# The first four heads' operands laid into rows by products with zeros and ones, and divisions on three engines, in a fused attention and FFN block

## Chip, cores and metric

The kernel runs on one core of one Trainium2 chip. The metric is the device time of one launch in microseconds; lower is better. TensorE (PE) does the products, VectorE (DVE) and ScalarE (ACT) read PSUM, GpSimd (POOL) does elementwise work on SBUF, and SyncE (SP) issues nearly all DMAs, in program order.

## The reference, cut to what matters

Four batches of 1024 tokens, 16 heads of 8 values, with a three-value cross product term in the scores:

```
q, k, v = split(x @ Wq.T + bq), split(x @ Wk.T + bk), split(x @ Wv.T + bv)     # x: (4, 1024, 128)
cross_kv = cross(k @ Wks.T + bks, v @ Wvs.T + bvs)
scores = (q @ k.T + (q @ Wqs.T + bqs) @ cross_kv.T) * temp
out = softmax(scores) @ v
x = layernorm(x + out @ Wo.T + bo)
x = layernorm(x + relu(x @ W1 + b1) @ W2 + b2)
```

The products of the cross term are folded into the keys: `wqs_s` turns `cross` into an addend of k, `bqs_s` into one bias per head and key ("kb").

## The kernel before

**Operands.** Scores are computed in bf16, with q, k and kb each divided into three bf16 parts that add up to the f32 value (a cast, a difference, a cast, a difference: "a division"). For each head the parts are laid under each other as rows of `q_op` and `k_op`: 48 rows of products of q and k parts (8 values times 6 slots; the slots say which part of q meets which part of k), 3 rows of kb parts against rows of ones, and 3 rows of ones against the parts of the row maximum. Two heads share a slot of 128 rows, at rows 0 and 64; four heads are a group; q comes in two halves of 512 queries. A unit is one half of the queries with one group: unit 0 is group 0 with the first half, unit 1 group 1, unit 4 group 0 with the second half.

**How rows are laid.** A value's parts lie in other partitions than its rows, so they go through DRAM: `store` (L1007) writes the parts of a group's 32 partitions to `stacked_q` and `stacked_k`, three DMAs for each; `store_kb` (L1017) writes the kb parts; `load` (L1030) fetches rows into `q_op` and `k_op` with four DMAs, after the semaphore of the group's store; `load_kb` (L1040) fetches the kb rows with two.

**Order.** Each engine runs its own program, written from the same list of steps. `PROJECT_FIRST` is the list of jobs of the opening, which every engine walks in this order and does its part of; batches 0 to 3 follow, each with 8 units. In the opening DVE does all divisions (`split_first`, L767 to L770); POOL only adds the bias to v (`stage_v`, L909). In the batches POOL does them (`split`, L882 to L885).

**The row maxima.** Before a unit's exponentials, 16 tiles of 128 queries by 1024 keys are multiplied (`max_pass`, L437, two products a tile) and reduced on DVE (L821). In the opening ten steps do two tiles each: the 16 of unit 0 and four of unit 1. After the step with the first two tiles of unit 1 come `max_split` (POOL), five products of zeros (L534), and `max_rows`: PE turns the maxima (L513), ACT copies them (L659), SP stores them to DRAM (L1045) and fetches them back as rows (L1051). Ten more products of zeros (`warm_on`) wait for ACT's copy. PE's first score product of batch 0 (L420) waits for the fetched rows. SP's part of `max_rows` stands behind all its stores and loads of the opening.

```
PROJECT_FIRST = [("q", 0), ("q", 1), ("split_first", (0, 0)), ("ac", 0), ("ac", 1), ("bd", 0),
                 ("bd", 1), ("split_first", (0, 1)), ("k", 0), ("k", 1), ("k", 2), ("k", 3), ("kbias", 0), ("split_first", (1, 0)),
                 ("split_first", (1, 1)), ("split_first", (2, 0)), ("store", 0), ("store_kb", 0), ("load", 0),
...
```

Of the kernel before, what the change touches and what calls it, by code (L numbers as in the profile page):

```python
# [6 lines left out]
F32 = mybir.dt.float32  # L7
# [6 lines left out]
HD = D // H  # L14
# [25 lines left out]
for _name, _width in (  # L40
# [7 lines left out]
COL = {"bq": 0, "bk": 1, "bv": 2, "bksAC": 3, "bvsBD": 4, "temp": 5, "sign": 6, "b1": 7}  # L48
# [13 lines left out]
    "split_first": {"split": 1, "dve_step": 3},  # L62
# [22 lines left out]
NAMES = ("score", "row", "pv", "saved", "x", "split", "stored0", "stored1", "stored2", "stored3", "kb_stored", "loaded0", "loaded1", "loaded2", "loaded3",  # L85
# [44 lines left out]
def last_tail_jobs(half):  # L130
# [12 lines left out]
PROJECT_FIRST = [("q", 0), ("q", 1), ("split_first", (0, 0)), ("ac", 0), ("ac", 1), ("bd", 0),  # L143
                 ("bd", 1), ("split_first", (0, 1)), ("k", 0), ("k", 1), ("k", 2), ("k", 3), ("kbias", 0), ("split_first", (1, 0)),
                 ("split_first", (1, 1)), ("split_first", (2, 0)), ("store", 0), ("store_kb", 0), ("load", 0),
                 ("load_kb", 0), ("store", 1), ("load", 1), ("load_kb", 1), ("store", 2), ("load", 2), ("load_kb", 2),
                 ("store", 3), ("load", 3), ("load_kb", 3), ("v", 0), ("v", 1), ("stage_v", 0), ("stage_v", 1), ("stage_v", 2),
                 ("stage_v", 3)]
# [115 lines left out]
def build(nc, x, x_t, w, out):  # L264
# [43 lines left out]
    with ExitStack() as ctx:  # L308
        def sb(name, shape, dt):
# [3 lines left out]
        wt = sb("wt", [P, W_COLS], F32)  # L313
        zeros = sb("zeros", [P, HALF], BF16)
# [14 lines left out]
        rest = sb("rest", [P, TOK], F32)  # L329
        v_next = sb("v_next", [P, TILES, D], F32)  # L330
# [40 lines left out]
             ("w_first", "w_rest", "zeros_ready", "cleared", "v_zeroed", "prepared", "score_filled", "score_read", "row_filled", "row_read",  # L371
              "pv_done", "attn_saved", "x_loaded", "parts_split", "group0_stored", "group1_stored",
# [18 lines left out]
        def by_tile(bank):  # L391
            return bank.rearrange("p (t d) -> p t d", d=D)

# [7 lines left out]
        def _(pe):  # L401
            def emit(seg):
# [55 lines left out]
                def job(kind, i):  # L458
# [24 lines left out]
                    elif kind == "k":  # L483
# [4 lines left out]
                        if seg.opening and i == 0:  # L488
# [5 lines left out]
                                         stop=True).then_inc(S["score_filled"], 1)  # L494
                    elif kind == "kbias":

# [114 lines left out]
        def _(act):  # L611
            def emit(seg):
# [5 lines left out]
                def job(kind, i):  # L618
# [19 lines left out]
                    elif kind in ("q", "k", "kbias"):  # L638
                        bank = filled((kind, i))
                        which = ("q", "k", "kbias").index(kind)  # L640
                        if i == 0:
                            wait(act, S["parts_split"], seg.base["split"])
                        if kind == "q":
                            if seg.opening and i == 0:
                                act.wait_ge(S["prepared"], 2)
                            nc.scalar.activation(half_of(val[0], i), bank[:], ACT.Identity, scale=col("temp"),
                                                 bias=bq_t[:]).then_inc(S["score_read"], 1)
                        elif kind == "k":
                            nc.scalar.activation(val[1][:, KQ * i:KQ * (i + 1)], bank[:, 0:KQ], ACT.Identity,
                                                 bias=col("bk")).then_inc(S["score_read"], 1)  # L650
                        else:
                            for half in range(2):
                                rows = slice(KB_AT * half, KB_AT * half + H)
                                last = nc.scalar.activation(val[2][rows], bank[rows, :], ACT.Identity)
                            last.then_inc(S["score_read"], 1)
                    elif kind == "max_rows":
# [47 lines left out]

            act.wait_ge(S["zeros_ready"], 1)
# [5 lines left out]
        def _(dve):  # L711
            done = [0]

            def emit(seg):
# [36 lines left out]
                def job(kind, i):  # L751
# [6 lines left out]
                    elif kind == "split_first":  # L758

                        which, half = i  # L760
                        rows = KB_ROWS if which == 2 else P
                        cols = slice(HALF * half, HALF * (half + 1))
                        v, part, r = val[which][:, cols], parts[which][:, :, cols], rest[0:rows, cols]
                        source = (("q", half), ("k", 2 * half + 1), ("kbias", 0))[which]
                        dve.wait_ge(S["score_read"], seg.after("score", source))
                        wait(dve, S["parts_split"], seg.after("split", (kind, i)) - 1)
                        then(nc.vector.tensor_copy(part[:, 0, :], v))  # L767
# [76 lines left out]
        def _(pool):  # L844
            def emit(seg):
# [24 lines left out]
                def job(kind, i):  # L870
                    if kind == "split":
# [5 lines left out]
                        for g in range(GROUPS):  # L877
# [8 lines left out]
                                                ALU.subtract).then_inc(S["parts_split"], 1)  # L886
                    elif kind == "max_split":
# [86 lines left out]
        def _(sp):  # L974
# [4 lines left out]
            def emit(seg):  # L979
                def job(kind, i):  # L980
# [10 lines left out]
                    elif kind == "store":  # L991
# [5 lines left out]
                        for op in range(2):  # L997
                            split = ("split_first", (op, 1)) if seg.opening else ("split", op)
                            sp.wait_ge(S["parts_split"], seg.after("split", split))
                            alone(sp)  # L1000
                            for n, slots in ((0, slice(0, 3)), (1, slice(3, 5)), (2, slice(5, 6))):
                                width = slots.stop - slots.start
                                if op == 0:
                                    part = parts[0][rows, n, :].unsqueeze(1).broadcast_to([GH * HD, width, TOK])
                                else:
                                    part = parts[1][rows, 0:width, :]
                                sp.dma_start(stacked[op][rows, slots, :], part).then_inc(group_stored[i], 16)  # L1007
                    elif kind == "store_kb":

                        sp.wait_ge(S["parts_split"], seg.after("split", ("split_first", (2, 0)) if seg.opening  # L1010
                                                               else ("split", 2)))
# [7 lines left out]
                    elif kind == "load":  # L1019
# [5 lines left out]
                        for j in range(2):  # L1025
                            heads = slice(GH * g + j, GH * (g + 1), 2)
                            pairs = slice(2 * g, 2 * g + 2)
                            for op, src in ((q_op, stacked[0]), (k_op, stacked[1])):
# [3 lines left out]
                                    .then_inc(group_loaded[g], 16)  # L1032
                    elif kind == "load_kb":
# [42 lines left out]
def pack(i):  # L1076
# [29 lines left out]
    put("cols", np.asarray(i["L0_ffn_b1"], f).reshape(FC, P).T, COL["b1"])  # L1106
    for name, b in (("bv_row", get("bv")), ("bo_row", get("bo")), ("b2_row", np.asarray(i["L0_ffn_b2"], f))):
# [3 lines left out]
    return w  # L1111

# [12 lines left out]
```

## Time and profile before

| what | value |
|---|---|
| median of 3 runs | 821.7 us (821.59 to 822.09) |
| the profiled execution's own time | 822.3 us |
| its span, first to last instruction | 820.5 us |
| busy share of the span: PE, DVE, ACT, POOL | 93%, 80%, 78%, 26% |
| mean granted clock of TensorE | 0.976 of 2.4 GHz |

The span leaves out 1.8 us of the execution's time that lie around it. All times below are us from the span's start. The change touches the opening, which ends where PE multiplies the first scores of batch 0; what happens there is read from the chain of waits and from the timelines of single engines, not from the shares of the whole span.

### The profile page before, as it was taken

The page shows a single profiled execution, that of the slowest core. Times are in us where ns is not written, and L with a number is a line of the kernel's source. Part 1 is how long each engine was busy: PE and PEld are TensorE (multiplying, and loading weights), DVE is VectorE, ACT ScalarE, POOL GpSimd, SP SyncE. Part 2 cuts the span into 40 slices and gives each one's busy share as a digit, 9 for nine tenths or more (in the row PEclk, how much of TensorE's full clock was granted, in tenths as well). Part 3 has the DMA queues.
Part 4 walks back from the last instruction along what each step waited for, and adds up shares of the span by engine and source line. Part 5 has one row for each costly group of instructions (what it writes and reads, how often), then busy time and mean ns, then how long its engine had stood idle before and what let it go on. Part 6 is the DMA issues. An engine that isn't in the chain of part 4 may idle for free.

```text
span 820.5 us, 14610 instructions
## 1 busy us (share of the span) xinstructions
PE 764.5 (93%) x5059; PEld 232.1 (28%) x5061; DVE 658.5 (80%) x699; ACT 641.1 (78%) x1258; POOL 215.8 (26%) x339
## 2 busy tenths in 40 slices
PE   8389999999999999999999999999999999999976
PEld 4012222332222223332232223232232223222333
DVE  8588898789889888789889888789898988898012
ACT  4005988888888998888888988888888898888851
POOL 4100121333041422524031432524031302212121
PEclk9559999999999999999999999999999999999999
DMA  3760000055032000146132000135132000100000
GB/s 112 179 148 1 3 3 4 16 105 133 18 84 44 3 2 3 29 85 144 19 92 45 4 1 3 29 83 137 28 69 43 4 1 4 29 3 3 3 26 14
DMA packets 28681, 36.00 MB, mean 44 GB/s; under 512 B 7936, under 2 KB 16896, under 8 KB 28608
## 3 DMA queue, kind: packets, MB, share of 16 engines
q1 hardware_dynamic: 28608, 35.08, 18.8%
q8 instruction: 40, 0.66, 0.4%
q14 instruction: 33, 0.27, 0.1%
HBM read 18.94 MB, written 16.12 MB: 43 GB/s over the span
## 4 chain that ended last, share of the span: by engine, by line
PE 74%; DVE 10%; ACT 9%; issue 4%; DMA 1%; SPq 0%; POOL 0%; ACTq 0%; POOLq 0%; DVEq 0%
PE pv_bank L453 28%; PE score_bank L420 26%; ACT probs L694 8%; DVE neg_max L821 6%; PE score_bank L583 4%; PE score_bank L568 4%; PE row_bank L437 3%; PE score_bank L528 2%; PE score_bank L473 2%; PE score_bank L555 1%; PE score_bank L492 1%; PE score_bank L508 1%; PE score_bank L481 1%; PE pv_bank L534 1%; PE score_bank L493 1%
## 5 line engine op out<-in xcount | busy, mean ns | idle before, releaser
L821 DVE TENSOR_REDUCE neg_max<-row_bank 128x1 f32<-128x1024 f32 x512 | 612.6, 1220 | 106.0 <-PE row_bank L437 99.2
L694 ACT ACTIVATE probs<-score_bank 128x512 f32<-128x512 f32 x1024 | 542.4, 600 | 87.8 <-PE score_bank L420 81.5
L437 PE MATMUL row_bank<-k_op,q_op 51*128 51x512 bf16 x1024 | 329.0, 393 | 24.1 <-DMA k_op<-stacked_kb 13.3
L420 PE MATMUL score_bank<-q_op,k_op 54*128 54x512 bf16 x1024 | 313.1, 383 | 18.9 <-ACT probs L694 14.8
L453 PE MATMUL pv_bank<-probs,v_cur 128*32 128x512 f32 x2048 | 273.5, 606 | 0.1
L420 PEld LDWEIGHTS score_bank<-q_op,k_op 54*128 54x128 bf16 x1024 | 70.7, 93 | 330.2 <-ACT probs L694 273.0
L437 PEld LDWEIGHTS row_bank<-k_op,q_op 51*128 51x128 bf16 x1024 | 68.3, 94 | 79.0 <-DVE neg_max L821 62.4
L895 POOL CAST max_parts<-neg_max 128x16 bf16<-128x16 f32 x32 | 6.3, 196 | 248.2 <-DVE neg_max L821 248.2
L453 PEld LDWEIGHTS pv_bank<-probs,v_cur 128*32 128x32 f32 x2048 | 40.3, 108 | 79.5 <-issue 57.1
L659 ACT ACTIVATE max_row<-pv_bank 128x128 bf16<-128x128 f32 x32 | 8.9, 277 | 42.9 <-PE pv_bank L513 40.2
L936 POOL TENSOR_TENSOR pre_ln<-y_raw,x_b 128x128 f32<-128x128 f32 x28 | 12.9, 461 | 111.4 <-ACT y_raw L675 111.4
L568 PE MATMUL score_bank<-x1T,wt 128*128 128x512 f32 x64 | 35.2, 639 | 0.0
L731 DVE BATCH_NORM_STATS2 stats<-pre_ln 128x6 f32<-128x128 f32 x64 | 16.6, 282 | 20.5 <-POOL pre_ln L936 20.5
L583 PE MATMUL score_bank<-wt,hid 128*128 128x128 f32 x224 | 32.4, 288 | 0.0
L583 PEld LDWEIGHTS score_bank<-wt,hid 128*128 128x128 f32 x224 | 27.1, 191 | 11.1 <-issue 7.9
L909 POOL TENSOR_TENSOR v_cur<-v_next,wt 128x256 f32<-128x256 f32 x16 | 12.4, 779 | 50.5 <-ACT v_next L663 33.6
L684 ACT ACTIVATE hid<-score_bank,wt 128x512 f32<-128x512 f32 x32 | 22.0, 687 | 4.3 <-PE score_bank L568 1.7
L929 POOL TENSOR_TENSOR pre_ln<-wo_raw,resid_bo 128x512 f32<-128x512 f32 x7 | 8.9, 1271 | 61.4 <-ACT wo_raw L672 47.4
L866 POOL TENSOR_SCALAR y<-pre_ln,mean_var,rstd 128x128 f32<-128x128 f32 x28 | 21.9, 794 | 1.2 <-POOL rstd L860 1.2
L866 POOL TENSOR_SCALAR x<-pre_ln,mean_var,rstd 128x128 f32<-128x128 f32 x28 | 21.9, 795 | 1.2 <-POOL rstd L860 1.2
L700 ACT ACTIVATE attn<-pv_bank 128x512 f32<-128x512 f32 x32 | 19.1, 597 | 3.0 <-PE pv_bank L453 1.3
L942 POOL TENSOR_TENSOR resid_bo<-resid_in,wt 128x512 f32<-128x512 f32 x8 | 10.2, 1273 | 41.9 <-DMA resid_in<-x 37.2
(114 smaller groups left out, 436.1 us busy)
## 6 DMA issues: line engine op xcount, KB each, us to landing
q_op<-stacked_q SPq DMA_DIRECT2D x32, 192.0 KB
k_op<-stacked_k SPq DMA_DIRECT2D x32, 192.0 KB
stacked_q<-q_parts SPq DMA_DIRECT2D x16, 192.0 KB, 3.2
stacked_k<-k_parts SPq DMA_DIRECT2D x16, 192.0 KB, 3.0
xT<-x_t SPq DMA_DIRECT2D x4, 512.0 KB, 4.2
stacked_q<-q_parts SPq DMA_DIRECT2D x16, 128.0 KB, 3.3
stacked_k<-k_parts SPq DMA_DIRECT2D x16, 128.0 KB, 3.0
resid_in<-x SPq DMA_DIRECT2D x8, 256.0 KB, 3.0
```

The lines of the kernel that those rows point to most:

```text
L420: nc.tensor.matmul(bank[:], k_op[rows, 2 * g + pair, c * P:(c + 1) * P], q_op[rows, 2 * g + pair, qh * HALF:(qh + 1) * HALF], start=True, ...
L437: mm = nc.tensor.matmul(half_of(bank, kh), q_op[r:r + KB, 2 * g + pair, q0:q0 + P], half_of(k_op[r:r + KB, 2 * g + pair], kh), start=True, ...
L453: mm = nc.tensor.matmul(pv_bank[VW * hh:VW * (hh + 1), :], v_cur[:, c, GH * g + hh, :], probs[:, c % PROBS_RING, hh, :], start=(c == 0), s ...
L473: nc.tensor.matmul(bank[0:rows, :], lhs, half_of(xT, i), start=True, stop=True).then_inc(S["score_filled"], 1)
L568: nc.tensor.matmul(bank[:], W("w1", c * P, P), x1T[:], start=True, stop=True).then_inc(S["score_filled"], 1)
L583: mm = nc.tensor.matmul(bank[:, 0:D], hid[:, c, t * P:(t + 1) * P], W("w2", c * P, P), start=(c == 0), stop=(c == FC - 1))
L684: nc.scalar.activation(hid[:, i[1], :], bank[:], ACT.Relu, bias=col("b1", i[1])).then_inc(S["score_read"], 1)
L694: nc.scalar.activation(probs[:, c % PROBS_RING, hh, :], bank[:], ACT.Exp).then_inc(S["score_read"], 1)
L700: nc.scalar.activation(attn[:, qh, g, :], pv_bank[:], ACT.Identity).then_inc(S["attn_saved"], 1)
L731: last = nc.vector.bn_stats(stats[:, t, :], pre_ln[:, t, :])
L821: nc.vector.tensor_reduce(neg_max[:, unit % 2, hh, t:t + 1], bank[:], AX_X, ALU.max, negate=True).then_inc(S["row_read"], 1)
L866: last = nc.gpsimd.tensor_scalar(to[:, t, :], pre_ln[:, t, :], mean_var[:, t, 0:1], rstd[:, t:t + 1], ALU.subtract, ALU.mult)
```

## The change

- A new input `choices` holds 24 matrices of zeros and ones (48 x 128, bf16, 288 KB together). ACT issues its load as its first instruction.
- Group 0's rows of `k_op`, and those of `q_op` for the first half, are no longer stored and loaded. `build_q` multiplies the three q parts by three choices (32 rows, one product of 512 columns per part) for each pair of heads; `build_k` does so with the three k parts (32 rows) and the three kb parts (48 rows), for each half of the keys and each pair: 6 + 24 products. ACT copies each result to its rows and adds the rows of ones by a bias column.
- The second half of group 0's q still goes through DRAM, as `store_q` (3 DMAs) and `load_q` (2), at the end of SP's opening.
- ACT writes the first part of q's first half and of k itself, as a second bf16 copy of the same bank, so `split_first` on DVE has three instructions instead of four and is left with q's first half and k. POOL divides kb and then q's second half (`split_late`, semaphore `late_split`).
- q's second half is multiplied after the `build_k` of the first key half. SP stores k before q, and waits for `late_split` ahead of q.

```
+PROJECT_FIRST = [("ac", 0), ("bd", 0), ("ac", 1), ("bd", 1), ("q", 0), ("k", 0), ("k", 1), ("kbias", 0), ("k", 2), ("k", 3),
+                 ("split_first", (0, 0)), ("split_first", (1, 0)), ("split_late", 2), ("split_first", (1, 1)),
+                 ("build_q", 0), ("build_q", 1), ("build_k", (0, 0)), ("build_k", (0, 1)), ("q", 1), ("split_late", 0),
+                 ("build_k", (1, 0)), ("build_k", (1, 1)), ("store", 1), ("store_kb", 0), ("load", 1), ("load_kb", 1),
+                 ("store", 2), ("load", 2), ("load_kb", 2), ("store", 3), ("load", 3), ("load_kb", 3), ("store_q", 0),
+                 ("load_q", 0), ("v", 0), ("v", 1), ("stage_v", 0), ("stage_v", 1), ("stage_v", 2), ("stage_v", 3)]
...
 max_pass (PE)
-                        if t == 0 and hh == 1:
+                        if seg.opening and unit == 0:
+                            if t == 0 and hh in (1, 3):
+                                wait(pe, S["score_read"], seg.after("score", ("build_k", (1, hh // 2))))
+                        elif t == 0 and hh == 1:
...
 job (PE)
+                    elif kind == "build_k":
+                        half, p = i
+                        cols = slice(half * HALF, (half + 1) * HALF)
+                        wait(pe, S["parts_split"], seg.after("split", ("split_first", (1, half))))
+                        wait(pe, S["late_split"], seg.after("late", ("split_late", 2)))
+                        bank = score_slot((kind, i))
+                        for n in range(3):
+                            nc.tensor.matmul(bank[:], choice(6 + 3 * p + n, 2 * 16), parts[1][0:2 * 16, n, cols],
+                                             start=(n == 0), stop=False)
+                        for n in range(3):
+                            mm = nc.tensor.matmul(bank[:], choice(12 + 6 * half + 3 * p + n, KB_ROWS), parts[2][:, n, :],
+                                                  start=False, stop=(n == 2))
...
 job (ACT)
+                            if seg.opening:
+                                last = nc.scalar.activation(parts[1][:, 0, cols], bank[:, 0:KQ], ACT.Identity,
+                                                            bias=col("bk"))
...
+                    elif kind == "build_k":
+                        half, p = i
+                        bank = filled((kind, i))
+                        nc.scalar.activation(half_of(k_op[:, p, :], half), bank[:], ACT.Identity,
+                                             bias=col("ones_k")).then_inc(S["score_read"], 1)
...
+            act.dma_start(choose[:], choices[:]).then_inc(S["choices_loaded"], 16)
...
 job (POOL)
+                    elif kind == "split_late":
+                        rows = KB_ROWS if i == 2 else P
+                        cols = slice(0, HALF) if i == 2 else slice(HALF, TOK)
+                        v, part, r = val[i][:, cols], parts[i][:, :, cols], rest_late[0:rows, :]
+                        pool.wait_ge(S["score_read"], seg.after("score", ("kbias", 0) if i == 2 else ("q", 1)))
...
 job (SP), store
+                        for op in (1, 0) if seg.opening else (0, 1):
+                            if seg.opening and op == 0:
+                                sp.wait_ge(S["late_split"], seg.after("late", ("split_late", 0)))
...
 job (SP)
+                    elif kind == "store_q":
+                        sp.wait_ge(S["late_split"], seg.after("late", ("split_late", 0)))
+                        alone(sp)
+                        for n, slots in enumerate(SLOTS[0]):
+                            part = parts[0][0:2 * 16, n, HALF:TOK].unsqueeze(1).broadcast_to([2 * 16, len(slots), HALF])
+                            sp.dma_start(stacked[0][0:2 * 16, slots[0]:slots[-1] + 1, HALF:TOK], part)\
+                                .then_inc(group_stored[0], 16)
+                    elif kind == "load_q":
+                        sp.wait_ge(group_stored[0], seg.after("stored0", ("store_q", 0)))
```

**PE, from the first products with x to the row maxima.** Before (`xT` is x, `w_ac` the folded weights, `cross` the cross product):

```order
L473 MATMUL score_bank<-xT,wt 128x512 x2
L473 MATMUL score_bank<-xT,w_ac 112x512 x2
L477 MATMUL row_bank<-xT,w_ac 112x512 x2
L492 MATMUL score_bank<-xT,wt 128x256
L493 MATMUL score_bank<-cross,wqs_s 128x256
...
L499 MATMUL score_bank<-cross,bqs_s 16x512 x2
L508 MATMUL score_bank<-wt,xT 128x128 x8
L437 MATMUL row_bank<-k_op,q_op 128x512 x36
```

And with the change (`choose` holds the choices; the first wait of each job is shown):

```order
L488 MATMUL score_bank<-xT,w_ac 112x512 [waits score_read,x_loaded]
L488 MATMUL score_bank<-xT,wt 128x512 [waits score_read,x_loaded]
L537 MATMUL score_bank<-cross,bqs_s 16x512 [waits score_read,row_read]
L516 MATMUL score_bank<-q_parts,choose 128x512 [waits score_read,parts_split,choices_loaded]
L526 MATMUL score_bank<-k_parts,choose 128x512 [waits score_read,late_split,parts_split]
L526 MATMUL score_bank<-k_parts,choose 128x512 x2
L529 MATMUL score_bank<-kb_parts,choose 128x512 x3
...
L488 MATMUL score_bank<-xT,wt 128x512 [waits score_read,x_loaded]
...
L546 MATMUL score_bank<-wt,xT 128x128 x3
L452 MATMUL row_bank<-k_op,q_op 128x512 [waits row_read,score_read]
```

The second product of q (the last L488) has moved from first place to behind two `build_k`, which wait for POOL's `late_split`, and v (L546) stands behind four of them.

**SP, the stores and loads of the opening** up to the row maxima, with the change (before, this stretch began with six stores, two kb stores and six loads of group 0, and nothing stood between group 3's loads and `stacked_max`):

```order
L1079 DMA stacked_k<-k_parts 32x3072 [waits cleared,parts_split]
L1079 DMA stacked_q<-q_parts 32x3x1024 [waits late_split]
L1091 DMA stacked_kb<-kb_parts 48x1x512 [waits late_split]
L1104 DMA q_op<-stacked_q 48x2x1024 [waits group1_stored]
...
L1104 DMA q_op<-stacked_q 48x2x1024 [waits group3_stored]
...
L1113 DMA stacked_q<-q_parts 32x3x512 [waits late_split]
L1113 DMA stacked_q<-q_parts 32x2x512
L1120 DMA q_op<-stacked_q 48x2x512 [waits group0_stored]
L1135 DMA stacked_max<-max_row 128x128 [waits max_copied]
```

The group stores now begin with group 1's k; its q waits for POOL's second division, and group 0's second half of q is stored and loaded last, ahead of the row maxima.

## Rows read from the trace of the kernel before

**Rows 1.** The page: granted TensorE clock in 40 slices of 20.5 us, in tenths.
```profile
PEclk9559999999999999999999999999999999999999
```
**Rows 2.** The chain that ended last, in order of time, 0 to 110 us: start, duration, what.
```profile
22.62 1.10 DVE kb_parts L770
...
27.57 4.34 DMA k_op<-stacked_kb
31.97 1.09 PE row_bank L437 x4
...
56.02 0.29 ACT max_row L659
56.33 1.45 DMA stacked_max<-max_row
...
58.06 1.54 DMA q_op<-stacked_max
59.65 0.39 PE score_bank L420
```
**Rows 3.** Timeline of SP, 0 to 110 us: start, duration, what it issues.
```profile
27.91 1.25 SPq L1007 DMA_DIRECT2D stacked_q<-q_parts  x3
29.25 1.87 SPq L1007 DMA_DIRECT2D stacked_k<-k_parts  x3
33.66 0.32 SPq L1030 DMA_DIRECT2D q_op<-stacked_q  x1
...
36.16 1.32 SPq L1007 DMA_DIRECT2D stacked_q<-q_parts  x3
...
44.35 2.55 SPq L1007 DMA_DIRECT2D stacked_q<-q_parts  x3
...
52.58 0.57 SPq L1040 DMA_DIRECT2D k_op<-stacked_kb  x2
```
**Rows 4.** Timeline of DVE, 0 to 110 us: a cast of k, a cast of kb.
```profile
17.39 0.43 DVE L767 CAST k_parts<-k_val 128x512 bf16<-128x512 f32 x1
...
19.84 0.76 DVE L767 CAST kb_parts<-kb_val 48x512 bf16<-48x512 f32 x1
```
**Rows 5.** Timeline of ACT, 0 to 110 us: reads of the weights' product, q, k, kb.
```profile
6.66 0.26 ACT L624 ACTIVATE b_ac<-score_bank,wt 112x1 f32<-112x1 f32 x1
7.38 1.64 ACT L646 ACTIVATE q_val<-score_bank,bq_t,wt 128x512 f32<-128x512 f32 x2 [0.46 <-PE score_bank L473]
...
13.17 0.47 ACT L649 ACTIVATE k_val<-score_bank,wt 128x256 f32<-128x256 f32 x1 [2.52 <-PE score_bank L493]
...
16.74 1.18 ACT L654 ACTIVATE kb_val<-score_bank 16x512 f32<-16x512 f32 x2 [0.51 <-PE score_bank L499]
```
**Rows 6.** POOL's groups by line and form, whole span: kb's cast and difference.
```profile
L883 POOL TENSOR_TENSOR rest<-kb_val,kb_parts 48x512 f32<-48x512 f32 x3 | 3.4, 1148 | 0.4
...
L882 POOL CAST kb_parts<-kb_val 48x512 bf16<-48x512 f32 x3 | 1.8, 602 | 0.0
```
**Rows 7.** Timeline of POOL, 0 to 110 us: v's staging.
```profile
19.57 3.59 POOL L909 TENSOR_TENSOR v_cur<-v_next,wt 128x256 f32<-128x256 f32 x4 [11.51 <-ACT v_next L663]
```
**Rows 8.** Timeline of PE, 0 to 110 us: f32 products, v's, and products of zeros.
```profile
8.04 1.88 PE L473 MATMUL score_bank<-xT,w_ac 128*112 128x512 f32 x4
...
16.63 2.05 PE L508 MATMUL score_bank<-wt,xT 128*128 128x128 f32 x16
...
53.83 1.91 PE L534 MATMUL pv_bank<-zeros 128*128 128x512 bf16 x4 [0.33 <-issue]
...
60.19 1.04 PE L534 MATMUL pv_bank<-zeros 128*128 128x512 bf16 x4
```
**Rows 9.** Busy time by stretch: length, PE, PEld, DVE, ACT, POOL, PEclk, DMA share, GB/s.
```profile
4.00:6.00 2.00, 2.00 (x10) 1.77 (x9) 1.89 (x3) 0.00 (x0) 2.00 (x2) 1.00 1.04 433
...
22.00:26.00 4.00, 0.00 (x0) 0.00 (x0) 1.68 (x2) 0.00 (x0) 1.16 (x2) 0.69 0.22 40
```
**Rows 10.** The same view over longer stretches: the row maxima of unit 0.
```profile
31.90:56.00 24.10, 19.69 (x46) 2.98 (x49) 21.22 (x18) 0.00 (x0) 0.84 (x4) 0.50 0.79 180
```

More of the change, by code:

```diff
@@ L61 @@
     "split": {"split": 1, "pool_step": 3},
-    "split_first": {"split": 1, "dve_step": 3},
+    "split_first": {"split": 1, "dve_step": 2},
+    "split_late": {"late": 1, "pool_step": 3},
+    "build_q": {"score": 1},
+    "build_k": {"score": 1},
+    "store_q": {"stored0": 16 * 3},
+    "load_q": {"loaded0": 16 * 2},
     "store_kb": {"kb_stored": 32},
@@ L261, in product, with build @@
         return self.base["pv"] - (-2 - n) if ("pv", (-1, TILES - 1)) in self.number else 0
-def build(nc, x, x_t, w, out):
+def build(nc, x, x_t, w, choices, out):
     opening = Segment(opening_steps())
@@ L642, in job @@
                             wait(act, S["parts_split"], seg.base["split"])
+                            wait(act, S["late_split"], seg.base["late"])
                         if kind == "q":
@@ L760, in job @@
                         which, half = i
-                        rows = KB_ROWS if which == 2 else P
                         cols = slice(HALF * half, HALF * (half + 1))
-                        v, part, r = val[which][:, cols], parts[which][:, :, cols], rest[0:rows, cols]
-                        source = (("q", half), ("k", 2 * half + 1), ("kbias", 0))[which]
+                        v, part, r = val[which][:, cols], parts[which][:, :, cols], rest[:, cols]
+                        source = (("q", half), ("k", 2 * half + 1))[which]
                         dve.wait_ge(S["score_read"], seg.after("score", source))
                         wait(dve, S["parts_split"], seg.after("split", (kind, i)) - 1)
-                        then(nc.vector.tensor_copy(part[:, 0, :], v))
                         then(nc.vector.tensor_tensor(r, v, part[:, 0, :], ALU.subtract))
@@ L996, in job @@
                         rows = slice(GH * HD * i, GH * HD * (i + 1))
[L997 to L999 removed]
+                        for op in (1, 0) if seg.opening else (0, 1):
+                            if seg.opening and op == 0:
+                                sp.wait_ge(S["late_split"], seg.after("late", ("split_late", 0)))
+                            else:
+                                sp.wait_ge(S["parts_split"], seg.after("split", ("split_first", (1, 1)) if seg.opening
+                                                                       else ("split", op)))
                             alone(sp)
@@ L1008, in job @@
                     elif kind == "store_kb":
-                        sp.wait_ge(S["parts_split"], seg.after("split", ("split_first", (2, 0)) if seg.opening
-                                                               else ("split", 2)))
+                        if seg.opening:
+                            sp.wait_ge(S["late_split"], seg.after("late", ("split_late", 2)))
+                        else:
+                            sp.wait_ge(S["parts_split"], seg.after("split", ("split", 2)))
                         alone(sp)
@@ L1111, in pack, with pack_choices @@
     return w
+def pack_choices():
+    ones = np.zeros((KB_ROWS, CHOICES, P), np.uint16)
+    for p in range(2):
+        for j in range(2):
+            h = 2 * p + j
+            for n in range(3):
+                for op in range(2):
+                    for slot in SLOTS[op][n]:
+                        for d in range(HD):
+                            ones[HD * h + d, 6 * op + 3 * p + n, 64 * j + 6 * d + slot] = 0x3F80
+                for half in range(2):
+                    ones[KB_AT * half + h, 12 + 6 * half + 3 * p + n, 64 * j + KM + n] = 0x3F80
+    return ones.reshape(KB_ROWS, CHOICES * P).view(np.float32)
 def kernel(**inputs):
```

73 lines of the change are left out of this document (56 added, 17 removed).

## The prediction

> **What bounds the kernel now.** The page comes first. Its line of granted clock [rows 1] shows TensorE at half speed in the second and third slice of 40 and nearly nowhere else, and the change edits only that part, the opening. So the question is when PE multiplies batch 0's first scores: what the opening gains or loses moves everything behind it, as nothing behind it is edited.
>
> The chain of waits in order of time says what sets that moment [rows 2]. DVE's divisions, one behind the other, end with kb's at 23.7; SP then stores kb and fetches group 0; the last kb rows land at 31.9; PE starts the maxima at 31.97; ACT copies them at 56.02, that is 24.05 later; SP stores them at 56.33 and fetches them back, and the scores start at 59.65, 3.3 behind that store's issue. I call these three lengths *maxima*, *copy* (0.3) and *round trip*.
>
> SP's own timeline is what the chain doesn't show [rows 3]. Group 1's stores begin at 27.91, group 2's at 36.16, group 3's at 44.35, and the last load's issue ends at 52.58 + 0.57 = 53.15. A group takes 8.2 to 8.8: some 3.2 for issuing stores, 2.54 until the last lands (29.25 + 1.87 = 31.12 to 33.66), 2.5 for issuing loads. SP is thus free 3.2 before the copy is done at 56.33. That is all the slack there is, and the change puts more on SP behind it.
>
> **What is removed.** Group 0's 12 group stores and loads, and its two kb loads, leave SP. The wait for DRAM from 23.7 to 31.9 leaves the path of the maxima: 8.2. DVE loses three casts of 0.43 [rows 4], all of kb's division and that of q's second half.
>
> **What is added ahead of the maxima.** ACT's reading of the weights' product ends at 6.66 + 0.26 = 6.9 [rows 5]. Behind it now stand five f32 products (1.88 for two [rows 8]): 4.7, to 11.7, where q came first before and hid that wait. ACT reads q twice (1.64 for two [rows 5]): 13.4; k 0 and k 1 twice each (0.47): 15.3; kb (1.18): 16.5, or 16.3 with the overlap of neighbours. ACT is the engine that is late there.
>
> POOL's division of kb: two casts of 0.60, two differences of 1.15 [rows 6], and three waits for its own step, 0.13 each (0.4 idle for three in the same rows): 3.9. DVE divides k at the same time. The nearest row is the other way about: with POOL staging v (19.57 to 23.16 [rows 7]) DVE's cast of kb took 0.76, against 0.43 alone [rows 4], and POOL's own four took 0.90 each. I take 4.2 (3.9 to 4.8). kb's parts are there at **20.5**. The six products of `build_q` are done by then, and DVE's k (three instructions a half) runs under POOL's work, so both cost nothing; if POOL were quick, DVE's second half of k, due near 21, would only hold the third `build_k`.
>
> The choices are loaded beside the weights. Nothing in the trace loads from two queues; between nothing and 288 KB at 433 GB/s [rows 9], 0.7, the weights' landing can slip; PE's warming products hide most of it. I take nothing and keep 0.7. The Trainium skill speaks against the change here (DMA: Bandwidth & Descriptors, "Issuing engines are not separate DMA queues"): transfers started by different engines run on the same 16 DMA engines and interleave. By it the sum would be up to 0.7 higher; no run here shows it yet.
>
> **PE from 20.5 on.** The price of the 24 `build_k` products depends on the clock. Four products of 512 columns took 1.91 at the low level (granted 0.5, 1.2 GHz) and 1.04 at the high one (2.4 GHz) [rows 8], so twelve take 5.7 or 3.1. They follow a stretch in which PE has only six narrow products from about 16 to 20.5. The row for a pause is 22 to 26, where the clock fell [rows 9]: PE had been idle since 18.7. The row for narrow products is the maxima themselves: 51 rows, PE busy 19.69 of 24.10, granted 0.50 throughout [rows 10]. Products of 32 and 48 rows behind a pause are nearest to that row, so I take the **low level**.
>
> - Two `build_k`: 20.5 + 5.7 = 26.2. q's second half, f32, 0.94 at the high level, 1.9 here: 28.1. ACT reads it: 0.8 and 0.2 of latency: 29.1. POOL divides it, without a rival on its ports: 3.9, as kb's. **q's parts are there at 33.0** (at the high level 29.5).
> - Two more `build_k`: 33.8. v, 2.05 at the high level [rows 8] and up to 4.1 at the low: 35.9 to 37.9. Maxima 24.05, copy 0.3: the row maxima wait for SP from 60.3 to 62.3 (at the high level from 54.0).
>
> **SP from q's parts on.** Group 1's k is long stored. q's three issues 1.25, landing 2.5, loads 2.5 [rows 3]: +6.3. Groups 2 and 3 as before, 8.2 and 8.8: +23.3. Then `store_q`: 1.25 to issue, 2.5 to 4.1 to land (behind group 3's loads), `load_q` 0.7: **+28** (27.5 to 29.5). SP reaches the row maxima at 33.0 + 28 = 61.0, against 56.33.
>
> So at the low clock SP (61.0) and PE (60.3 to 62.3) arrive together, and scores start 3.3 later, at 64.3 to 65.6. I take 64.7: **+5.0**. The profiled execution's 822.3 becomes 827.3; it stands 0.6 above the median, so **826.7**. The 8.2 taken off the path have gone into waiting for POOL, into slow products, and into SP's longer line. Group 1's rows are due at the maxima's 17th tile, some 19 after the start by the 24.05 for 18 tiles and their turning, and land 6.3 + 4.34 [rows 2] after q's parts, before that at either level; groups 2 and 3 keep their distance; v's staging slips to before 45, due past 60. None of these costs.
>
> **Rivals.** *The products run at the high level.* For it: PE is at full clock until 18.7 in the trace and the pause is short. Then q's parts come at 29.5, SP is free at 57.5, scores start at 60.8: +1.1. The maxima are copied by 54.3, so PE's ten products of zeros end near 57.6 and PE idles over 3 before the scores; if the clock falls there, batch 0's first steps run slow: each of the first three holds four products of zeros, 0.87 more at the low level, 2.6 together. +1.1 to +3.7, in the middle **824.1**. The Trainium skill (TensorE: Matmul & The Clock Gate, "What's actually happening") says that "the default state is throttled, and activity releases the throttle". By it 24 products back to back would pull the clock up, and this rival would be the forecast; the maxima of unit 0, at the low level for 24 us, don't bear it out.
>
> *Faster: SP's queue shrinks.* With group 0's 1.5 MB gone, each group's stores might land while SP issues, so that a group costs 5.7 of issues and not 8.2. At the high clock SP is then done 28 less four landings (2.5 for each group, 1 of `store_q`), 19.5 after q's parts, at 49, and the maxima set the start: 54.3 + 3.3 = 57.6, -2.0, **819.7**. It decides if SP needs less than 24.8 from q's parts to the row maxima, at the high clock. Against it: each of the three groups still moves its bytes between two waits for landing, and no group in the rows is under 8.2.
>
> **Chances.** The forecast 0.60, the high clock 0.30, the faster queue 0.10. 0.2% is 1.6 us, about what a measurement of this kernel can tell from no change: 820.1 to 823.3. The forecast's range is all slower; of the high clock I put 0.12 within 0.2% (no clock loss at the scores) and 0.18 slower. So faster 0.10, same 0.12, slower 0.78. The upper end adds to the forecast the 0.6 more for kb, 0.7 for the choices, 1.5 on SP and v at the low level: 830. The lower end takes in most of the high-clock case and leaves out the faster one: 821.
>
> **What would show it.** Right: POOL's division of kb ends near 20.5, and the first `build_k` product starts right behind it; granted clock 0.5 while the `build_k` run; POOL's second division ends near 33; SP issues `stacked_max` right behind `load_q`, some 28 after that; the scores start near 64.7. Wrong: `stacked_max` issued in answer to ACT's copy, with SP idle before it; `build_k` products of 0.22 each; a group that takes SP under 6; or a change in the batches behind the scores.

## The result, and the profile after

The changed kernel takes 831.5 us (median of four runs, 829.2 to 838.6) against 821.6 for the kernel before, measured beside it: 1.0124 times as long, 95% interval 1.0096 to 1.0152. It is slower, as forecast, but by 9.9 us and not by 5.0, and lies outside the range. The profiled execution took 831.9, its span 830.0; rows below are from it, in us from the span's start.

The page's line of granted clock answers to [rows 1]: the second and third slice stay at half, and the first fell from 9 to 8:

```profile
PEclk8559999999999999999999999999999999999999
```

The scores of batch 0 start at 70.23, against 59.65 [rows 2] and a forecast of 64.7. To see where the 5.5 beyond the forecast arose, I follow the same steps in the same order.

**Weights.** The view of DMA issues, 0 to 10 us (bytes of each, time from issue to landing), and the timeline of DVE, where the first reader of the weights stands:

```profile
wt<-weights SPq DMA_DIRECT2D x1, 440.0 KB, 5.5
choose<-choices ACTq DMA_DIRECT2D x1, 288.0 KB, 5.1
```
```profile
6.22 0.21 DVE L887 TENSOR_SCALAR bq_t<-wt 128x1 f32<-128x1 f32 x1 [4.58 <-DMA wt<-weights]
```

Before, the 440 KB landed in 3.4 and this reader ran at 4.1. Loaded beside the choices, they land 2.1 later. The timeline of PE shows what follows:

```profile
6.24 0.47 PE L478 MATMUL score_bank<-wt 128*128 128x112 f32 x2 [1.79 <-DMA wt<-weights]
...
8.15 2.02 PE L488 MATMUL score_bank<-xT,w_ac 128*112 128x512 f32 x2 [0.91 <-ACT b_ac L662]
...
11.67 1.91 PE L488 MATMUL score_bank<-xT,w_ac 128*112 128x512 f32 x2
...
24.78 1.43 PE L526 MATMUL score_bank<-k_parts,choose 32*128 32x512 bf16 x3 [3.06 <-issue]
...
37.87 3.78 PE L546 MATMUL score_bank<-wt,xT 128*128 128x128 f32 x16
41.58 0.61 PE L452 MATMUL row_bank<-k_op,q_op 51*128 51x512 bf16 x4
...
70.23 0.39 PE L432 MATMUL score_bank<-q_op,k_op 54*128 54x512 bf16 x1 [2.20 <-DMA q_op<-stacked_max]
```

In these rows an f32 product of 512 columns counts as two instructions. PE is idle for 1.79 before the weights, has little to do up to 8.15, and then one f32 product (x2) takes 1.9 to 2.0, where two (x4) took 1.88 before [rows 8]. The view of busy time by stretch (columns as in [rows 9]) has the granted clock beside it, for these products and for the `build_k`:

```profile
8.00:14.00 6.00, 5.85 (x7) 2.32 (x8) 3.95 (x6) 1.07 (x3) 0.05 (x1) 0.50 0.14 57
26.00:30.00 4.00, 4.00 (x10) 0.82 (x9) 0.00 (x0) 0.69 (x1) 0.00 (x0) 0.50 0.47 98
```

So the first f32 products now run at 1.2 GHz as well. The five of them end at 15.7, not 11.7, and ACT ends kb at 19.67, not 16.3.

**POOL.** Its two divisions, from the timeline of POOL:

```profile
19.92 0.89 POOL L951 CAST kb_parts<-kb_val 48x512 bf16<-48x512 f32 x1 [11.87 <-ACT kb_val L701]
20.96 1.41 POOL L952 TENSOR_TENSOR rest_late<-kb_val,kb_parts 48x512 f32<-48x512 f32 x1
22.50 0.88 POOL L953 CAST kb_parts<-rest_late 48x512 bf16<-48x512 f32 x1
23.53 1.15 POOL L954 TENSOR_TENSOR kb_parts<-rest_late,kb_parts 48x512 bf16<-48x512 f32 x1
33.33 0.61 POOL L951 CAST q_parts<-q_val 128x512 bf16<-128x512 f32 x1 [8.65 <-ACT q_val L685]
...
36.13 1.15 POOL L954 TENSOR_TENSOR q_parts<-rest_late,q_parts 128x512 bf16<-128x512 f32 x1
```

kb takes 4.76 beside DVE's work and ends at 24.68; q takes 3.95 alone and ends at 37.28. The first `build_k` product starts at 24.78, right behind kb's parts.

**SP.** The timeline of SP, from q's parts to the row maxima:

```profile
37.36 1.26 SPq L1079 DMA_DIRECT2D stacked_q<-q_parts  x3
...
43.21 1.24 SPq L1079 DMA_DIRECT2D stacked_k<-k_parts  x3
...
51.79 1.25 SPq L1079 DMA_DIRECT2D stacked_k<-k_parts  x3
...
60.35 1.25 SPq L1113 DMA_DIRECT2D stacked_q<-q_parts  x3
65.03 0.78 SPq L1120 DMA_DIRECT2D q_op<-stacked_q  x2
65.85 0.43 SPq L1135 DMA_DIRECT2D stacked_max<-max_row  x1
```

Groups 2 and 3 take 8.6 each. The row maxima's store is issued 28.6 behind q's parts. ACT copied the maxima at 65.05 + 0.28 = 65.33, so PE and SP arrive within 0.5 of each other. The chain of waits then has the round trip:

```profile
65.85 2.51 DMA stacked_max<-max_row
...
68.67 1.52 DMA q_op<-stacked_max
...
70.23 0.39 PE score_bank L432
```

The store takes 2.51 behind `load_q`, against 1.45 [rows 2].

| step | forecast | measured |
|---|---|---|
| weights landed | 4.1 | 6.2 |
| ACT ends kb | 16.3 | 19.7 |
| kb's parts | 20.5 | 24.7 |
| q's parts | 33.0 | 37.3 |
| copy done | 60.3 to 62.3 | 65.3 |
| SP at the row maxima | 61.0 | 65.85 |
| scores | 64.7 | 70.2 |

### The profile page after: what moved, and what is told of

Same layout as the page of the kernel before. It is cut to its first block, busy times and chain, and to the rows that moved or that the text cites. A ratio compares the mean times of both kernels' runs of the same rounds, so it can differ in the third digit from the quotient of the medians.

```text
span 830.0 us, 14689 instructions
## 1 busy us (share of the span) xinstructions
PE 779.5 (94%) x5091; PEld 236.2 (28%) x5091; DVE 653.8 (79%) x688; ACT 647.0 (78%) x1269; POOL 223.1 (27%) x347
## 4 chain that ended last, share of the span: by engine, by line
PE 74%; ACT 9%; DVE 6%; issue 5%; DMA 3%; SPq 2%; POOL 1%; ACTq 0%; POOLq 0%; DVEq 0%
PE pv_bank L468 28%; PE score_bank L432 25%; ACT probs L752 8%; DVE neg_max L878 5%; PE score_bank L621 4%; PE score_bank L606 4%; PE row_bank L452 3%; PE score_bank L488 2%; PE score_bank L566 2%; DMA stacked_q<-q_parts 2%; PE score_bank L507 1%; PE score_bank L593 1%; PE score_bank L508 1%; PE score_bank L546 1%; PE score_bank L496 1%
## 5 line engine op out<-in xcount | busy, mean ns | idle before, releaser
L790 DVE BATCH_NORM_STATS2 stats<-pre_ln 128x6 f32<-128x128 f32 x64 | 16.5, 282 | 20.5 <-POOL pre_ln L1005 20.5
```

## The experiments

Two things had to be told apart: what the load beside the weights costs, and which of low clock, POOL's late division and SP's line costs the rest. Each result gives the median of the kernel's own runs and, with its 95% interval, the ratio to the kernel before on the same chip. The experiments were measured in three sets, in which the kernel before had medians of 821.7, 822.5 and 822.0 (8, 19 and 25 runs); across sets the ratios are the safer comparison.

**The load alone**, put into the kernel before, of zeros that nothing reads:

```
+            act.dma_start(choose[:], choices[:]).then_inc(S["choices_loaded"], 16)
```

> The kernel before, with the 288 KB of choices loaded from ACT's queue as its first instruction and used by nobody. Theory (load): the load itself holds back the first weights by 2.1 us (6.2 instead of 4.1, as in the changed kernel), DVE's line of preparations and divisions shifts by as much, and the first scores start near 61.7: 823.8 us. Rival (bytes): the load costs only its bytes, 0.7 us at 433 GB/s, and the rest of the late weights has another cause: weights at 4.8, 822.4 us.

826.6 us, 1.0056 (1.0035 to 1.0076). The 440 KB land in 5.4, and the scores start at 62.45, 2.8 later than before. PE's first two f32 products take 3.62 (granted 0.50 from 8 to 11). By the medians the load costs 4.6 to 5.0 with no other part of the change present; the profiled execution was the fastest of the five, 824.0.

**The same bytes over 128 rows** of 2.25 KB, where the load above has 48 rows of 6 KB:

```
-        choose = sb("choose", [KB_ROWS, 24 * P // 2], F32)
+        choose = sb("choose", [P, 576], F32)
```

> e1 with the same 288 KB laid over 128 partitions of 2304 bytes instead of 48 of 6144. Theory (queues): it is a second queue beside the weights that holds them back, and they land at 6.2 again. Rival (rows): it is the 48 long rows, and the weights land near 4.8.

822.8 us, 1.0011 (0.9999 to 1.0023). The DMA view of this kernel:

```profile
wt<-weights SPq DMA_DIRECT2D x1, 440.0 KB, 4.3
choose<-choices ACTq DMA_DIRECT2D x1, 288.0 KB, 4.2
```

The weights slip by 0.9, not 2.0; PE is idle for only 0.35 before them and keeps its pace (two f32 products 1.98). The scores start at 61.14. By the medians the bytes are the smaller part of the price, 0.2 to 0.9 of 4.6 to 5.0, and the shape of the load is the larger; in the two profiled executions the start of the scores still slips by 1.5 of the 2.8. The view of busy time from 4 to 6 us, with 48 rows and with 128, shows where the shape acts:

```profile
4.00:6.00 2.00, 0.59 (x2) 0.00 (x0) 0.00 (x0) 0.00 (x0) 2.00 (x2) 1.00 0.97 260
```
```profile
4.00:6.00 2.00, 1.65 (x10) 0.88 (x8) 0.90 (x2) 0.00 (x0) 2.00 (x2) 1.00 1.07 431
```

The DMA engines are busy nearly all the time in both, but beside the 48 long rows they move 260 GB/s (241 in the changed kernel), and 431 beside the 128, as in the kernel before (433 [rows 9]).

**The choices last**: the changed kernel, with their load issued by SP behind the second part of the weights.

```
-            act.dma_start(choose[:], choices[:]).then_inc(S["choices_loaded"], 16)
...
             sp.dma_start(wt[:, W_FIRST:], w[:, W_FIRST:]).then_inc(S["w_rest"], 16)
+            sp.dma_start(choose[:], choices[:]).then_inc(S["choices_loaded"], 16)
```

> The changed kernel, with the choices issued by SP behind the second weights instead of by ACT at the start. Theory (load): the weights land at 4.1 again, PE doesn't pause ahead of them, the f32 products that follow run at the high clock, POOL ends the division of kb near 21 instead of 24.7, and the scores start 3.5 to 4 us earlier, near 66.5: 828 us. Rival (queue): what is late is POOL and ACT behind the products, so the weights come back to 4.1 but kb's parts stay past 23 and the time at 830 or more.

828.0 us (827.3 to 832.6), 1.0077 (1.0061 to 1.0094): 3.5 less than the changed kernel by the medians, 3.9 by the ratios. The weights land in 3.4 again. In its profiled execution, the slowest of the five, the first f32 products are slow all the same (2.02 for the first, 1.77 for the next), and kb's parts come at 22.2, the scores at 67.48. A second thing goes with its 832.6: from the first scores to the end it takes 763.3, where the changed kernel takes 759.8, and the granted clock fell once more in it, to 0.50 from 80 to 88, where the changed kernel has 1.00.

**q's second half behind the maxima**: the last kernel, with `store_q` and `load_q` behind `max_rows` on SP.

```
-    steps[-1].jobs.append(("warm_on", WARMING))
+    steps[-1].jobs += [("store_q", 0), ("load_q", 0), ("warm_on", WARMING)]
```

> e2, with the store and load of group 0's second half of q moved on SP from ahead of the row maxima to behind them. Theory (both arrive together): SP gets to the row maxima 5.5 us earlier, but ACT's copy is then what it waits for; the start gains the round trip's 1.06 us (2.51 to land behind those loads, 1.45 without) and the half microsecond by which SP was later: 1 to 1.6 us under e2, near 826.5 us. Rival (SP alone is the bound): 5 us under e2, near 823 us.

827.5 us, 1.0074 (1.0051 to 1.0097), the same as without the move. The timeline of SP, and the chain:

```profile
54.99 0.57 SPq L1128 DMA_DIRECT2D k_op<-stacked_kb  x2
60.71 0.35 SPq L1133 DMA_DIRECT2D stacked_max<-max_row  x1
```
```profile
61.32 3.38 PE pv_bank L571 x10
64.70 0.32 PE score_bank L431
```

SP is now free at 55.6 and waits for ACT's copy, at 60.7; nothing is won, as PE is as late as SP was. Behind the copy it is PE's ten products of zeros (3.38), and not the round trip, that end last. This execution also ran its first f32 products at the high pace. So up to the copy it shows the forecast's own opening, without the load's delay: kb's parts at 20.3, q's at 32.9, copy at 60.7. That its scores start at the forecast's 64.7 as well is in part luck, as the forecast got there by SP and the round trip.

**The pause filled** with ten products of zeros ahead of the first `build_k` (edit to the choices-last kernel):

```
-                 ("build_q", 0), ("build_q", 1), ("build_k", (0, 0)), ("build_k", (0, 1)), ("q", 1), ("split_late", 0),
+                 ("build_q", 0), ("build_q", 1), ("warm", 10), ("build_k", (0, 0)), ("build_k", (0, 1)), ("q", 1), ("split_late", 0),
```

> e2, with ten products of zeros (128 rows, 512 columns) on PE in the pause between the products that build q's rows and those that build k's. Theory (pause): the clock falls because PE idles ahead of the products that build k; with the pause filled they take 0.22 us each, q's second half is divided 3.5 us earlier and the scores start 3.5 to 5 us earlier than in e2: 823 to 824.5 us. Rival (products): the clock falls during these products anyway, most of them take 0.43 us, and the time is within 1.5 us of e2.

825.9 us, 1.0058 (1.0039 to 1.0077). The timeline of PE:

```profile
20.60 0.82 PE L529 MATMUL score_bank<-kb_parts,choose 48*128 48x512 bf16 x3
21.35 0.86 PE L526 MATMUL score_bank<-k_parts,choose 32*128 32x512 bf16 x3
22.14 1.46 PE L529 MATMUL score_bank<-kb_parts,choose 48*128 48x512 bf16 x3
```

Nine build products run at the high level, then the clock falls in the middle of a row of products that follow each other without a gap. The pause alone doesn't make the clock low: with zeros in it the fall comes later, and comes all the same. (A pause of 0.51 is left ahead of the first product.)

**The divisions alone**, in the kernel before: ACT writes the first parts, POOL divides kb, rows still go through DRAM.

```
-                 ("split_first", (1, 1)), ("split_first", (2, 0)), ("store", 0), ("store_kb", 0), ("load", 0),
+                 ("split_first", (1, 1)), ("split_late", 2), ("store", 0), ("store_kb", 0), ("load", 0),
...
-                        then(nc.vector.tensor_copy(part[:, 0, :], v))
```

> The kernel before with the divisions alone changed: ACT writes the first part of q and k itself, DVE loses that cast, POOL divides kb. Nothing is built by products and nothing is loaded more. Theory (line): DVE's line ends four casts (1.8 us) sooner and without kb; POOL's kb, 4.7 us beside DVE's divisions of k, ends near 22.3 instead of 23.7, and the scores start 1 to 1.5 us earlier: 820.5 us. Rival (sharing): DVE and POOL slow each other so far that kb ends at 24 or later: 822 us or more.

820.2 us, 0.9972 (0.9962 to 0.9982). kb's parts come at 22.06, the scores at 58.49, 1.2 earlier than before. This part of the change is a gain.

**v alone into PE's pause** (the kernel with q behind the maxima, v moved ahead of `build_k`):

```
-                 ("build_q", 0), ("build_q", 1), ("build_k", (0, 0)), ("build_k", (0, 1)), ("q", 1), ("split_late", 0),
+                 ("build_q", 0), ("build_q", 1), ("v", 0), ("v", 1), ("build_k", (0, 0)), ("build_k", (0, 1)), ("q", 1), ("split_late", 0),
```

> e3 with v alone moved, from behind the products that build k's rows into PE's pause ahead of them; q's second half stays late and on POOL. Theory (clock): v keeps the high level into the 24 products, they take 6 us instead of 11, and v's 3.3 leave the path: the maxima start near 27.5 instead of 36.8, SP is done near 53 behind q's late parts, and the scores start near 56.5: 818.5 us. Rival (line): what e5 won is q's early division, and the products fall to the low level in spite of v: 824 us or more.

822.0 us, 1.0001 (0.9988 to 1.0013), between what the two theories gave. The chain and the timeline of PE:

```profile
51.83 4.58 DMA stacked_max<-max_row
...
58.27 0.39 PE score_bank L431
```
```profile
19.42 0.80 PE L525 MATMUL score_bank<-k_parts,choose 32*128 32x512 bf16 x3 [0.79 <-issue]
...
58.27 0.39 PE L431 MATMUL score_bank<-q_op,k_op 54*128 54x512 bf16 x1 [4.85 <-DMA q_op<-stacked_max]
...
59.00 1.89 PE L571 MATMUL pv_bank<-zeros 128*128 128x512 bf16 x4
```

All 24 build products run at the high level, and ACT copies the maxima at 49.93. Then SP is the later one: q's parts come at 28.4 from POOL, SP is free at 51.8, and the store takes 4.58 behind the loads of group 3. PE is idle for 4.85 meanwhile, and the first products of zeros behind that run at the low level.

**q early as well**: to the above, kb's bias product ahead of k, q's second half multiplied early and divided by DVE behind k, and v's staging held until DVE is done.

```
+PROJECT_FIRST = [("ac", 0), ("bd", 0), ("ac", 1), ("bd", 1), ("q", 0), ("kbias", 0), ("k", 0), ("k", 1), ("k", 2), ("k", 3),
+                 ("q", 1), ("split_first", (0, 0)), ("split_first", (1, 0)), ("split_late", 2), ("split_first", (1, 1)),
+                 ("split_first", (0, 1)), ("build_q", 0), ("build_q", 1), ("v", 0), ("v", 1), ("build_k", (0, 0)), ("build_k", (0, 1)), ("build_k", (1, 0)), ("build_k", (1, 1)),
...
-                                sp.wait_ge(S["late_split"], seg.after("late", ("split_late", 0)))
+                                sp.wait_ge(S["parts_split"], seg.after("split", ("split_first", (0, 1))))
```

> e3, and q's second half is multiplied ahead of the products that build k's rows and divided by DVE behind k, so that POOL divides kb alone; kb is multiplied ahead of k; v is multiplied in PE's pause. Theory (line): the changed kernel loses by the line kb's division, twelve products, q's product, ACT, POOL's division of q, SP's stores, so with q's parts ready near 22 SP is free near 46, the maxima start near 26 (products at the high clock) to 31 (low), and the scores start at 54 to 59: 816 to 821 us, at or under the kernel before. Rival (maxima): the maxima start no earlier than in e3 (36.9), since POOL and DVE hold each other up: 826 us or more.

**815.3 us** (815.18 to 815.31), 0.9916 (0.9900 to 0.9933): faster than both kernels. The timelines of PE and of SP:

```profile
18.01 2.02 PE L547 MATMUL score_bank<-wt,xT 128*128 128x128 f32 x16 [0.23 <-ACT q_parts L689]
19.97 0.82 PE L526 MATMUL score_bank<-k_parts,choose 32*128 32x512 bf16 x3
...
53.79 0.39 PE L432 MATMUL score_bank<-q_op,k_op 54*128 54x512 bf16 x1
```
```profile
22.90 1.27 SPq L1082 DMA_DIRECT2D stacked_q<-q_parts  x3
...
45.65 0.57 SPq L1133 DMA_DIRECT2D k_op<-stacked_kb  x2
50.31 0.35 SPq L1138 DMA_DIRECT2D stacked_max<-max_row  x1
```

kb's parts come at 18.3, q's at 22.8. The maxima start at 25.44 (before: 31.97), SP is free at 46.2 and stores them in answer to ACT's copy at 50.3, and PE's ten products of zeros run up to the scores. Those start 4.5 earlier than in the last kernel, and the low clock behind PE's idle time is gone: from the first score to the second set of zeros the chain takes 2.56, and took 4.13 there. These two make 6.1 of the 6.3 between the two profiled executions. The high level doesn't last to the end of the builds here: the last six slow down, the seventh three taking 1.03.

**v behind the builds again** (edit to the 815.3 kernel: `("v", 0), ("v", 1)` back to ahead of the stagings).

> e5 with v alone put back behind the products that build k's rows, so that PE pauses ahead of them again. Theory (clock): the products fall to the low level, 24 take 11 us instead of 6, v takes 2 to 3.8 behind them, the maxima start at 32 to 34 and the scores at 59.5 to 62: 821.5 to 824 us. Rival (line): q's early division is what counts, and the time stays under 818.5.

823.9 us (820.0 to 824.2), 1.0010 (0.9995 to 1.0024). The timeline of PE:

```profile
21.32 0.95 PE L529 MATMUL score_bank<-kb_parts,choose 48*128 48x512 bf16 x3
22.21 1.46 PE L526 MATMUL score_bank<-k_parts,choose 32*128 32x512 bf16 x3
...
27.77 3.78 PE L547 MATMUL score_bank<-wt,xT 128*128 128x128 f32 x16
31.48 0.90 PE L452 MATMUL row_bank<-k_op,q_op 51*128 51x512 bf16 x4
```

The clock falls in mid-row again, v then takes 3.78, and the maxima start 6.0 later. v's place alone is worth 7.7 by the ratios (8.6 by the medians of two sets).

**Zeros among the builds** (edit to the 815.3 kernel: 13 products of zeros between v and the last `build_k`).

> e5, with thirteen products of zeros (128 rows) put among the products that build k's rows. Theory (clock): they keep the high clock; the 24 products take 0.22 us each and the zeros 2.9 us together, 2.5 us less than 24 at 0.43, so the maxima start 2 us earlier than in e5 if e5 ran them at the low level. Rival: the clock falls anyway, and the zeros cost up to 5.6 us more than e5.

819.3 us, 0.9963 (0.9951 to 0.9975). With v ahead nearly all builds are at the high level anyway, so by PE's rows the zeros only take their time, 3.2 (0.96 for four, 0.75 for each three). In its profiled execution the first f32 products were slow too, so that run doesn't give their price apart.

**The load first** (edit to the 815.3 kernel: the choices again as ACT's first instruction).

> e5 with the choices loaded from ACT's queue at the start again, as in the changed kernel. Theory (load): the weights land 2.1 us later, and the f32 products behind them run at the low level for a while: 2 to 4 us over e5, 817.3 to 819.3, with more spread between runs. Rival: with the better order the line has room, and the time is within 0.8 us of e5.

819.5 us (818.6 to 821.8), 0.9969 (0.9956 to 0.9981): 4.3 more. The windows view of its first f32 products, and the timeline of PE:

```profile
8.90:13.40 4.50, 4.48 (x6) 1.86 (x7) 3.03 (x6) 0.69 (x1) 0.00 (x0) 1.00 0.00 2
```
```profile
8.92 2.02 PE L488 MATMUL score_bank<-xT,w_ac 128*112 128x512 f32 x2 [0.91 <-ACT b_ac L663]
10.73 1.91 PE L492 MATMUL row_bank<-xT,w_ac 128*112 128x512 f32 x2
```

The weights land in 5.5, the maxima start at 29.8 instead of 25.4. The reader should see the contradiction in these rows: one f32 product (x2) takes 1.9 to 2.0, as at the low level, and the granted clock beside it reads 1.00. The reading is 1.00 from the start of the span in every trace here, though the first eight products of zeros take 0.41 to 0.45 each, close to the 0.48 of the low level [rows 8]. Up to its first fall it doesn't tell the pace.

## Why the prediction was wrong

- **The load of the choices is the step that failed.** It was priced at nothing, 0.7 at most by its bytes at 433 GB/s, with "PE's warming products hide most of it". It cost 3.5 to 3.9 us in the changed kernel, 4.3 in the faster one and 4.6 to 5.0 in the kernel before. The weights came 2.1 late; the bias that ACT reads came 1.1 late for it, and five f32 products took 7.5 instead of the 4.7 that I had taken at the high level. The size was bounded by bytes at 433 GB/s, but beside 48 long rows the DMA engines moved 241 from 4 to 6 us. What a late start does to PE's pace was not followed at all: the first f32 products were slow in all three profiled executions with this load first, and in two of the nine with the weights on time. The Trainium skill's rule that I weighed against this (DMA: Bandwidth & Descriptors, "Issuing engines are not separate DMA queues") holds in the trace: 3.4 became 5.5 for the weights with another engine's load beside them. The sum by it, 0.7 more, was still too low.
- **kb's parts** were due 4.2 behind ACT's kb. They took 5.0: 0.25 before POOL starts and 4.76 for its four instructions, a little over the upper bound of 4.8. Together with the 3.4 above, this is the whole slip from 20.5 to 24.7.
- **The low level for the `build_k`** was right: 5.6 for twelve, granted 0.50. The reason given, products of few rows behind a pause, was half of it. Behind a pause they are slow, but a long pause is not needed: with zeros in it the clock still fell in mid-row, and so it did without v, behind a pause of 1.12. Where v's products ran in the pause they kept 2.4 GHz, for all 24 in one kernel, in spite of a pause of 0.79 ahead of them, and for at least the first 18 in the 815.3 one. The rival of the high clock is what these two show: with v in the pause alone, PE did idle before the scores and its clock did fall there, as the rival had it. Its time, 822.0, is no test of the rival's 824.1, as the load, v and `store_q` stand elsewhere in that kernel. The Trainium skill (TensorE: Matmul & The Clock Gate, "What's actually happening") has activity releasing the throttle. By that reading the 24 products back to back should have pulled the clock up; in the changed kernel they stayed at 0.50, and in the kernels of 825.9, 823.9 and 815.3 us it fell while they ran; the rows decide here.
- **q's parts to SP's row maxima**: 28 forecast, 28.6 measured. **SP and PE arrive together**: 0.5 apart. The move of `store_q` shows that SP alone is not the bound, and v in the pause, behind which SP is the later one, that PE alone is not.
- **The round trip** took 4.4, not 3.3: the store lands in 2.51 behind `load_q`. `load_q` was in the sum for SP's line, but not for the DMA that follows it.
- **The faster SP queue** is out: groups 2 and 3 took SP 8.6 each in the changed kernel, and no less than 8.0 in the experiments.

The misses add up: 3.4 until kb, 0.8 on POOL, 0.1 up to q's parts, 0.6 on SP's line and 1.1 in the round trip make 5.9 before rounding; I had taken the scores 0.4 above SP's own arrival plus round trip, so 5.5 are left, from 64.7 to 70.2. Of these the profiled execution's time shows 4.6 (831.9 against 827.3). The rest lies behind the scores: from there to the end the kernel before took 760.9, with a granted clock of 0.96 in the first 40 us, and the changed kernel 759.8, with 1.00. Of all these steps only the load was taken away by itself; the others are read from the profiled execution.

What stays open: why the DMA engines move less beside long rows in few partitions, as the number of rows and their length were changed together; why v holds the clock up behind it for longer than zeros do; and what decides at which pace PE's first f32 products run. Among the kernels with the weights on time, two profiled executions out of nine had them slow with granted clock 1.00. The kernel with the choices last and the one with q behind the maxima are the same program up to there, and one was slow, one not. In the two slow ones the weights' products just before still took 0.75 and 0.40, against 0.45 to 0.60 and 0.27 in the fast ones with the same order, so the pace had not risen yet. The changed kernel's runs spread over 9 us. The slow first products and a second fall of the clock behind the scores, as in the choices-last kernel, could be parts of that, but no run shows it.

## What to carry to other kernels

Price a load that is added beside a critical one by the landing time of both and by its shape, not by its bytes alone; or issue it behind, if its reader is late anyway. Where one engine's chain is shortened, follow what the moved work waits for: here the rows laid by products gained only once q's division no longer stood behind it and SP's line began early. Products of few rows behind a pause are costed at the low level; with the load behind the weights, moving v, work that was needed anyway, into that pause and taking q's division early turned the same edit from a loss into a gain of about 7 us.

## What was not expected of the hardware

- A load of 288 KB in 48 rows of 6 KB on a second queue moved the landing of 440 KB from 3.4 to 5.4 us; the same bytes in 128 rows of 2.25 KB moved it to 4.3. From 4 to 6 us the DMA engines moved 260 GB/s beside the first and 431 beside the second, busy for 97% and more in both.
- The granted clock fell from 1.00 to 0.50 while `build_k` products of 32 and 48 rows ran without gaps (products of 512 columns went from 0.25 to 0.46 us each).
- An f32 product of 512 columns took 2.02 us with a granted clock of 1.00 beside it, in three profiled executions, and 1.08 in others.
- A 32 KB store landed in 1.5 us with SP's queue idle, 2.5 behind two loads, and 4.6 behind a whole group's.
- Beside DVE's work POOL's four instructions on kb took 4.76 (alone 3.9, estimated from [rows 6]), and DVE's difference of k rose from 0.69 to 1.45.
